# Four-bit rounding: the addend moved from two VectorE operations to two ScalarE passes, with shorter scales and one engine for the scale product

## The diff under test

VectorE's two operations for `big` go. ScalarE makes it from the clamped `a`: a Square with a factor, rounded to bf16 as it is written, then an Identity with a bias. The scales take six small operations in place of eight. VectorE makes both halves of the scale product, GpSimd none. The turned product `hqT` lies in memory of spent tiles.

```diff
+BEND = (2.0 ** 23 / 12.0) ** 0.5
+LIFT = 5.5 * 2.0 ** 20
+LEAST_STEP, STEP = FP8_LEAST * (1.0 + 2.0 ** -10), 2.0 ** 20 - 4.0
...
     def scales(self, dve, m, sixth):
-        st.done(dve.tensor_scalar(amax, amax, 1.0 / FP4_MAX, gscale, ALU.mult, ALU.mult))
-        st.done(dve.tensor_scalar(amax, amax, FP8_MAX, 0.0, ALU.min, ALU.max))
-        st.done(dve.tensor_scalar(power.bitcast(I32), amax.bitcast(I32), POWER, None, ALU.bitwise_and))
-        st.done(dve.tensor_scalar(step, power, FP8_LEAST, 1.5 * 2.0 ** 20, ALU.max, ALU.mult))
+        st.done(dve.tensor_scalar(amax, amax, sixth, FP8_MAX, ALU.mult, ALU.min))
+        st.done(dve.tensor_scalar(step, amax, LEAST_STEP, STEP, ALU.max, ALU.mult))
         st.done(dve.tensor_tensor(sc8, amax, step, ALU.add))
...
     def spread(self, dve, m, x, gscale):
...
-        st.done(dve.tensor_scalar(a, a, FP4_MAX, -FP4_MAX, ALU.min, ALU.max))
-        st.done(dve.tensor_scalar(big.bitcast(I32), a.bitcast(I32), POWER, None, ALU.bitwise_and))
-        dve.tensor_scalar(big, big, 1.0, 1.5 * 2.0 ** 22, ALU.max, ALU.mult).then_inc(self.split_done, 1)
+        dve.tensor_scalar(a, a, FP4_MAX, -FP4_MAX, ALU.min, ALU.max).then_inc(self.split_done, 1)
+
+    def magic(self, act, m):
+        act.wait_ge(self.split_done, m + 1)
+        k = len(self.pieces)
+        for at in self.pieces:
+            act.activation(self.bent[:, at], self.a[:, at], ACT.Square, scale=BEND).then_inc(self.bent_ready, 1)
+        for n, at in enumerate(self.pieces):
+            act.wait_ge(self.bent_ready, m * k + n + 1)
+            act.activation(self.big[:, at], self.bent[:, at], ACT.Identity, bias=self.core.lift[:, 0:1]).then_inc(self.lifted, 1)
 
     def round(self, pool, m):
-        pool.wait_ge(self.split_done, m + 1)
         k = len(self.pieces)
-        for at in self.pieces:
+        for n, at in enumerate(self.pieces):
+            pool.wait_ge(self.lifted, m * k + n + 1)
             pool.tensor_tensor(self.a[:, at], self.a[:, at], self.big[:, at], ALU.add).then_inc(self.added, 1)
...
 # stage_l3_xattn, ScalarE
                     heads(t)
+                    if t > TC and t % TC == 0:
+                        ahead.magic(act, t // TC - 2)
+                ahead.magic(act, NC - 2)
 # stage_l3_xattn, GpSimd
-                    if t > TC and t % TC == 0:
+                    if t > TC + 1 and t % TC == 1:
                         ahead.round(pool, t // TC - 2)
...
 # stage_l3_ffn, ScalarE
                         gate(n + 1)
+                    fh[n % 2].magic(act, n // 2)
+                    if n == 2:
+                        late.magic(act, NC - 1)
                     if n:
                         down(n - 1)
 # stage_l3_ffn, GpSimd
                     fh[u].round(pool, c)
-                    finish_second(n)
 # stage_l3_ffn, VectorE
                 def finish_h(n):
...
-                    fh[n % 2].finish_piece(dve, n // 2, hq[n % 2][:].rearrange("p i k n -> p (i k n)"), 0).then_inc(hq_ready, 1)
+                    for piece in range(HALF):
+                        fh[n % 2].finish_piece(dve, n // 2, hq[n % 2][:].rearrange("p i k n -> p (i k n)"), piece).then_inc(hq_ready, 1)
```

More of the change, by code:

```diff
@@ L95, in __init__ @@
         self.eps = self.sb("eps_column", [P, 1])
+        self.lift = self.sb("fp4_lift", [P, 1])
+        self.fp4_sixth = self.sb("fp4_sixth", [P, 2])
         self.rows = self.sb("bias_rows", [1, NROWS])
@@ L222, in _ @@
                 pool.memset(core.eps[:], EPS)
+                pool.memset(core.lift[:], LIFT)
                 pool.memset(core.zero[:], 0.0)
@@ L3393, in on_vector @@
             st.done(dve.reciprocal(alpha[:], alpha[:]))
+            for n, given in enumerate(("s_in", "s_down")):
+                st.done(dve.tensor_scalar(core.fp4_sixth[:, n:n + 1], self.w(given), 1.0 / FP4_MAX, 0.0, ALU.mult, ALU.max))
     PIECES = 18
@@ L3415, with __init__ @@
 class Fp4Blocks:
-    STEPS = 12
-    def __init__(self, s, name, n, small=None):
-        self.nb = n // BLOCK
+    STEPS = 8
+    def __init__(self, core, s, name, n, small=None):
+        self.core, self.nb = core, n // BLOCK
         if small is None:
-            small = s.sb(f"{name}_small", [P, 3, self.nb])
-        self.amax, self.power, self.least = (small[:, k, 0:self.nb] for k in range(3))
+            small = s.sb(f"{name}_small", [P, 2, self.nb])
+        self.amax, self.least = (small[:, k, 0:self.nb] for k in range(2))
         self.step, self.sc8, self.inv = (s.sb(f"{name}_{x}", [P, self.nb]) for x in ("step", "sc8", "inv"))
-        self.a, self.big = s.sb(f"{name}_a", [P, n]), s.sb(f"{name}_big", [P, n])
-        self.steps, self.split_done, self.added, self.rounded = (
-            s.sem(f"{name}_{x}") for x in ("steps", "split_done", "added", "rounded"))
+        self.a, self.bent, self.big = s.sb(f"{name}_a", [P, n]), s.sb(f"{name}_bent", [P, n], BF16), s.sb(f"{name}_big", [P, n])
+        self.steps, self.split_done, self.bent_ready, self.lifted, self.added, self.rounded = (
+            s.sem(f"{name}_{x}") for x in ("steps", "split_done", "bent_ready", "lifted", "added", "rounded"))
         self.pieces = [slice(at, at + CH) for at in range(0, n, CH)]
@@ L3437, in across, with split @@
         return wide(ap[:].unsqueeze(2), [P, self.nb, BLOCK])
-    def split(self, dve, m, x, gscale):
+    def split(self, dve, m, x, gscale, sixth):
         self.peaks(dve, m, x)
-        self.scales(dve, m, gscale)
+        self.scales(dve, m, sixth)
         self.spread(dve, m, x, gscale)
@@ L3446, in peaks, with scales @@
         st.done(dve.tensor_reduce(self.amax, self.blocks(x), AX.X, ALU.max, apply_absolute_value=True))
-    def scales(self, dve, m, gscale):
+    def scales(self, dve, m, sixth):
         st = Steps(dve, self.steps, m * self.STEPS + 1)
-        amax, power, least, step, sc8, inv = self.amax, self.power, self.least, self.step[:], self.sc8[:], self.inv[:]
-        st.done(dve.tensor_scalar(amax, amax, 1.0 / FP4_MAX, gscale, ALU.mult, ALU.mult))
-        st.done(dve.tensor_scalar(amax, amax, FP8_MAX, 0.0, ALU.min, ALU.max))
-        st.done(dve.tensor_scalar(power.bitcast(I32), amax.bitcast(I32), POWER, None, ALU.bitwise_and))
-        st.done(dve.tensor_scalar(step, power, FP8_LEAST, 1.5 * 2.0 ** 20, ALU.max, ALU.mult))
+        amax, least, step, sc8, inv = self.amax, self.least, self.step[:], self.sc8[:], self.inv[:]
+        st.done(dve.tensor_scalar(amax, amax, sixth, FP8_MAX, ALU.mult, ALU.min))
+        st.done(dve.tensor_scalar(step, amax, LEAST_STEP, STEP, ALU.max, ALU.mult))
         st.done(dve.tensor_tensor(sc8, amax, step, ALU.add))
@@ L3460, in spread, with round @@
     def spread(self, dve, m, x, gscale):
-        st = Steps(dve, self.steps, m * self.STEPS + 9)
-        a, big = self.a[:], self.big[:]
+        st = Steps(dve, self.steps, m * self.STEPS + 7)
+        a = self.a[:]
         st.done(dve.scalar_tensor_tensor(self.blocks(a), self.blocks(x), gscale, self.across(self.inv), ALU.mult, ALU.mult))
-        st.done(dve.tensor_scalar(a, a, FP4_MAX, -FP4_MAX, ALU.min, ALU.max))
-        st.done(dve.tensor_scalar(big.bitcast(I32), a.bitcast(I32), POWER, None, ALU.bitwise_and))
-        dve.tensor_scalar(big, big, 1.0, 1.5 * 2.0 ** 22, ALU.max, ALU.mult).then_inc(self.split_done, 1)
-    def round(self, pool, m):
-        pool.wait_ge(self.split_done, m + 1)
+        dve.tensor_scalar(a, a, FP4_MAX, -FP4_MAX, ALU.min, ALU.max).then_inc(self.split_done, 1)
+    def magic(self, act, m):
+        act.wait_ge(self.split_done, m + 1)
         k = len(self.pieces)
         for at in self.pieces:
+            act.activation(self.bent[:, at], self.a[:, at], ACT.Square, scale=BEND).then_inc(self.bent_ready, 1)
+        for n, at in enumerate(self.pieces):
+            act.wait_ge(self.bent_ready, m * k + n + 1)
+            act.activation(self.big[:, at], self.bent[:, at], ACT.Identity, bias=self.core.lift[:, 0:1]).then_inc(self.lifted, 1)
+    def round(self, pool, m):
+        k = len(self.pieces)
+        for n, at in enumerate(self.pieces):
+            pool.wait_ge(self.lifted, m * k + n + 1)
             pool.tensor_tensor(self.a[:, at], self.a[:, at], self.big[:, at], ALU.add).then_inc(self.added, 1)
@@ L3496, in __init__ @@
         self.x = core.stream
-        self.fx = Fp4Blocks(s, "x", CH)
+        self.fx = Fp4Blocks(core, s, "x", CH)
         self.xn = s.sb("x_xn", [P, TC, D])
@@ L3531, in scales @@
     def scales(self, dve, c):
-        self.fx.scales(dve, c - self.first, self.core.w("l3f", "s_in"))
+        self.fx.scales(dve, c - self.first, self.core.fp4_sixth[:, 0:1])
     def spread(self, dve, c):
@@ L3537, in spread, with magic @@
         self.fx.spread(dve, c - self.first, self.flat(), self.core.w("l3f", "s_in"))
+    def magic(self, act, c):
+        self.fx.magic(act, c - self.first)
     def round(self, pool, c):
@@ L3561, in stage_l3_ffn @@
     with Scratch(core, "l3fb") as s:
-        small = s.ps("p_small", [P, 3, HALF * F // BLOCK])
```

(19 more changed lines are left out.)

## What the kernel has to compute

```python
def fake_quant_nvfp4(x, global_scale):
    xb = x.reshape(sh[:-1] + (sh[-1] // BLOCK, BLOCK))          # BLOCK = 16
    amax = jnp.max(jnp.abs(xb), axis=-1, keepdims=True)
    sc = jnp.clip(amax / FP4_MAX * global_scale, 0.0, FP8_MAX)   # 6.0, 448.0
    sc8 = sc.astype(jnp.float8_e4m3fn).astype(jnp.float32)
    dq = sc8 / global_scale
    safe_dq = jnp.where(dq == 0.0, 1.0, dq)
    a = jnp.clip(jnp.abs(xb) / safe_dq, 0.0, FP4_MAX)
    q = jnp.sign(xb) * _FP4_VALS[jnp.digitize(a, _FP4_MIDS)]     # 0 .5 1 1.5 2 3 4 6
    return (q * dq).reshape(sh)

gate_out = nvfp4_linear(x, gate_w, s_in[0])                      # 128 -> 512
up_out = nvfp4_linear(x, up_w, s_in[0])
hidden = jax.nn.silu(gate_out) * up_out
return nvfp4_linear(hidden, down_w, s_in_down[0])                # 512 -> 128
```

## Baseline

| what | value |
|---|---|
| time, median of 3 runs | 1084.75 us |
| the profiled execution: time, span | 1083.48 us, 1081.8 us |
| busy in the span: PE, DVE, ACT, POOL | 731.1, 758.2, 423.0, 382.4 us |
| 960 to 980 us: PE, DVE, ACT, POOL busy of 20 us | 4.17, 15.43, 5.09, 5.98 |
| 980 to 1000 us | 5.65, 19.10, 3.76, 6.34 |
| 1000 to 1020 us | 3.99, 19.17, 2.97, 8.89 |
| 1020 to 1040 us | 8.00, 17.45, 4.92, 13.20 |
| 1040 to 1060 us | 5.74, 17.27, 3.83, 11.05 |

### Its profile

How to read it: one execution, slowest core, us unless ns; L and a number is a source line. 1 busy time by engine, 2 the same in 40 slices (tenths; PEclk the granted TensorE clock), 3 DMA queues, 4 the chain that set the end, 5 groups by cost and what they waited for, 6 DMA issues and landing times. The chain is left out here.

```text
span 1081.8 us, 21737 instructions
## 1 busy us (share of the span) xinstructions
PE 731.1 (68%) x7905; PEld 530.0 (49%) x7915; DVE 758.2 (70%) x2378; ACT 423.0 (39%) x815; POOL 382.4 (35%) x478
## 2 busy tenths in 40 slices
PE   4788499366675849345599877876879999742222
PEld 2565244245453637323599624423569888730111
DVE  4789658789997346665488456584536889869985
ACT  3788452143332344232123244354445445421111
POOL 3544599533334231037244300000002232224554
PEclk9899699655555869555799968896989999965555
DMA  8500000011100041011644400000000000000000
GB/s 291 217 2 2 1 1 1 0 50 54 55 5 1 2 80 17 1 50 50 178 153 157 131 14 1 1 1 1 0 2 3 2 3 3 3 1 0 10 10 20
DMA packets 23419, 42.56 MB, mean 39 GB/s; under 512 B 2658, under 2 KB 13507, under 8 KB 22580
## 3 DMA queue, kind: packets, MB, share of 16 engines
q1 hardware_dynamic: 21044, 36.50, 10.2%
q0 software_dynamic: 2272, 4.69, 1.4%
HBM read 22.56 MB, written 8.40 MB: 29 GB/s over the span
## 5 line engine op out<-in xcount | busy, mean ns | idle before, releaser
L3154 POOL TENSOR_TENSOR l3x_probs<-l3x_E,l3x_inv 128x1024 f32<-128x1024 f32 x16 | 32.3, 2019 | 146.4 <-DVE l3x_inv L3196 146.4
L2105 POOL DMA_INDIRECT moe_replies<-l1gb_inbox x39 | 38.1, 977 | 56.6 <-DVE l1gb_inbox L2254 52.3
L2205 ACT ACTIVATE l1gb_hidden<-l1gb_hidden 128x512 f32<-128x512 f32 x39 | 24.6, 630 | 75.0 <-DVE l1gb_hidden L2240 71.0
L2151 PE MATMUL l1gb_p_h<-l1gb_xT,l1gb_w_now 128*128 128x128 f32 x312 | 44.7, 288 | 6.5 <-issue 5.1
L685 POOL TENSOR_TENSOR l0x_kspread<-l0x_kT,l0x_groupmask 128x512 f32<-128x512 f32 x32 | 32.7, 1042 | 43.2 <-ACT l0x_kT L609 43.1
L968 PE MATMUL l0f_p_h<-l0f_hpad,l0f_taps 128*128 128x512 f32 x96 | 43.2, 596 | 3.2 <-DVE l0f_hpad L1030 3.2
L2151 PEld LDWEIGHTS l1gb_p_h<-l1gb_xT,l1gb_w_now 128*128 128x128 f32 x312 | 39.5, 199 | 10.6 <-issue 9.1
L3472 POOL TENSOR_TENSOR l3fb_h_a<-l3fb_h_a,l3fb_h_big 128x512 f32<-128x512 f32 x16 | 22.6, 1434 | 60.1 <-DVE l3fb_h_big L3466 60.1
L3607 PE MATMUL l3fb_p_h<-identity_bf,l3fb_hq 128*128 128x128 bf16 x64 | 8.3, 310 | 52.7 <-DVE l3fb_hq L3486 49.6
L2160 PE MATMUL l1gb_p_y<-params_l1w,l1gb_hidden 128*128 x312 | 41.2, 276 | 0.7 <-ACT l1gb_hidden L2205 0.7
L2240 DVE TENSOR_TENSOR l1gb_hidden<-l1gb_p_h,params_l1g 128x512 f32<-128x512 f32 x39 | 26.8, 688 | 19.4 <-issue 11.8
(11 more groups left out here) (721 smaller groups left out, 2403.4 us busy)
## 6 DMA issues: line engine op xcount, KB each, us to landing
l1gb_w_now<-params_l1w SPq DMA_DIRECT2D x39, 256.0 KB, 2.3
params_l1w<-in_l1w SPq DMA_DIRECT2D x2, 2048.0 KB, 12.2
l_toeplitz<-s4d_lags SPq DMA_DIRECT2D x64, 64.0 KB
moe_slots<-l1f_blank SPq DMA_DIRECT2D x1, 2535.0 KB, 15.7
l1gb_inbox<-moe_slots SPq DMA_DIRECT2D x9, 260.0 KB, 4.9
params_l3x<-in_l3x SPq DMA_DIRECT2D x1, 2048.0 KB, 22.3
l1g_rows<-moe_replies SPq DMA_DIRECT2D x8, 256.0 KB, 5.3
params_l2x<-in_l2x SPq DMA_DIRECT2D x1, 1028.5 KB, 16.1
```

What stands on the lines that cost most here:

```text
L2105: pool.indirect_dma_start(moe.replies[:, :], bass.IndirectOffsetOnAxis(inbox[:, j, D:D + 1].bitcast(I32), 0), outbox[:, j, :], None).then_ ...
L2151: last = pe.matmul(p_h[j % 2][:, k * P:(k + 1) * P], w1_now[j % AHEAD][:, k * P:(k + 1) * P], xT[j % 2][:], start=True, stop=True)
L3154: pool.tensor_tensor(Pn[:], E[:], wide(inv[:].rearrange("p a j -> p j a").unsqueeze(3), [P, J, 2, S]), ALU.mult)\
```

## Forecast, written ahead of the run

The prediction took VectorE to set the last stage's pace. Its terms, 8.4 + 0.5 + 1 - 1.4, sum to about 8.5 us saved, giving 1076 us, with 1069 to 1084 us as the range.

## Measured

New time over old: 0.9849, so faster.

The changed kernel took 1067.95 us, the median of 4 runs (1064.65 to 1071.53), against 1085.51 us for four runs of the kernel before (1080.24 to 1086.76): 17.6 us less, a ratio of 0.9849 (95% interval 0.9803 to 0.9895).

The account below looks back on a forecast made before the run.

Parts of the forecast that it names:

- the pairs: Last stage: about 1.2 us net less VectorE work per pair, 8.4 us over seven pairs, and about 0.5 us in the last.
- the end of the attention stage: VectorE already waits 2.72 us for the rounding there; ScalarE's passes queue behind the last heads copy, charged 1.4 us.
- The late chunk: Rounding of the last chunk's input, during the last stage: savings and ScalarE detour about cancel, or gain 1 us.
- Waiting for GpSimd: Last-stage pairs: 7.4 us from clamp to rounded values against about 8 us until VectorE asks, so little new waiting.
- the milder rival: VectorE waits half a microsecond a pair for GpSimd, leaving about 1080 us; no separate chance given.
- The strongest way to be slower: Square outside Silu's activation table: two 1.28 us loads a pair on the rounding's path, about 1092 us; slower given 0.11.

## Review

### Why the prediction was right in its direction and short in its size

**The main cause.** VectorE's queue sets the time of the last stage (its waits there add up to 11.8 us before and 13.7 us after), and the stretch from its first product to the end got shorter by 16.65 us, from 118.2 to 101.55 us. Undoing the change in steps divides this up. With the smaller scales and both halves of the scale product on VectorE, but the addend still made there and GpSimd starting at once, the stretch was 118.65 us: no gain. With GpSimd made to wait for ScalarE on top of that, 115.1 us: 3.5 us less, in one execution of each (the times, 1083.55 and 1082.97 us, do not tell these two apart). With the addend's operations then off VectorE, the change itself, 101.55 us: a further 13.6 us, of which their durations explain about 12.5 us (an estimate: eight pairs at 1.45 us and 0.9 us for the last chunk's input). The addend's move carries the gain, and part of it is that GpSimd now starts about 1.9 us later and leaves VectorE alone for so long: with that gap filled by adds that nobody reads, the changed kernel took 1078.31 us in place of 1067.95 us. How many us go to each part depends on the order in which they are undone. Against the forecast's terms: the pairs gave 9.9 us (forecast 8.9), the last chunk's input 6.8 us (at most 1), the end of the attention stage nothing (a loss of 1.4), together 16.65 us of the 17.6 us (8.5).

**The pairs: right.** The prediction took 1.2 us a pair off VectorE, 8.4 us over seven pairs, and 0.5 us in the last, 8.9 us in all. With the late chunk's rounding left out of both kernels, the stretch fell by 9.9 us (98.4 to 88.5 us). The prices held: the two addend groups, 5.6 us each, went, and the second half of the scale product added 5.6 us (6.7 to 12.3 us). But that last price holds only behind the ScalarE passes: with the addend put back on VectorE and GpSimd starting at once the scale product took 17.9 us.

**The late chunk: the term that was mis-sized.** The prediction let "the late chunk's savings and its ScalarE detour about cancel, or gain 1 us". It gained 6.8 us: with that chunk's rounding left out the stretch was 19.8 us shorter before the change and 13.0 us shorter after it. Its VectorE operations, summed from the rows, fell from 22.2 to 14.2 us. About 3.2 us of this are four operations that no longer exist, two of which had cost 1.2 us each; the rest is operations that stayed and no longer met GpSimd's adds. The normalisation of its four tiles took 3.98 us before and 1.11 us after, its last product 1.75 and 0.68 us:

```profile
988.62 3.98 DVE L3521 TENSOR_SCALAR l3fb_x_xn<-x,x_mean_var,x_rstd 128x128 f32<-128x128 f32 x4
1022.29 1.75 DVE L3479 TENSOR_TENSOR l_xq<-l3fb_x_a,l3fb_x_sc 128x512 bf16<-128x512 f32 x1
```

```profile
986.36 1.11 DVE L3537 TENSOR_SCALAR l3fb_x_xn<-x,x_mean_var,x_rstd 128x128 f32<-128x128 f32 x4
1014.33 0.68 DVE L3495 TENSOR_TENSOR l_xq<-l3fb_x_a,l3fb_x_sc 128x512 bf16<-128x512 f32 x1
```

Some of it was given back, as the prediction had it: VectorE now waits 2.12 us for the first chunk's output, because ScalarE's copy for it queues behind the late chunk's addend.

```profile
1004.19 0.72 ACT L3482 ACTIVATE l3fb_x_big<-l3fb_x_bent,fp_lift 128x512 f32<-128x512 bf16 x1
1004.82 0.99 ACT L3665 COPY last_values<-l3fb_p_h 128x1024 bf16<-128x1024 bf16 x1
1006.94 1.12 DVE L3715 SCALAR_TENSOR_TENSOR x<-l3fb_p_y,fp_alpha,x 128x128 f32<-128x128 f32 x4 [2.12 <-PE l3fb_p_y L3633]
```

The rows that would have told were in the trace of before: 1.2 us for an operation on 32 columns whose like on 64 columns took 0.23 us. The prediction took durations from the rows and did not ask why two rows of one line differed. The two differ in where their tile lies, too: the late chunk's small tile is in SBUF, the pairs' (`p_small`) in PSUM, and the pairs' tensor_scalar operations on it took 0.22 to 0.29 us in every pair of every kernel here, also while GpSimd was adding (0.29 us at 1017.62 us after the change). Whether the late chunk's scales would escape the meetings in PSUM was not run.

**Why they differ.** VectorE's operations with both inputs in SBUF, and its tensor_scalar operations from SBUF to SBUF, took up to 1.1 us longer when a GpSimd add was running (1.25 us in place of 0.17 us for four columns, 1.75 in place of 0.68 us for the late chunk's last product); the product h, with one input in PSUM, took 1.40 to 1.41 us for its two halves in every pair of every kernel here. The Trainium skill, page "SBUF — State Buffer", section "Who interferes with whom", says so: VectorE and GpSimd share one pair of SBUF ports, an exclusive lock that a VectorE instruction needs when it has two SBUF inputs or runs in a two-port mode, and "issue order, not op shape, decides who blocks". The traces agree: in one pair of the kernel with the addend put back on VectorE, the scale product, issued 0.16 us before GpSimd's add, took 2.35 us for its two halves and held the adds to 3.32 us; with GpSimd made to wait they took 1.29 and 2.49 us. When GpSimd's gap was filled with adds that nobody reads, the stretch rose by 10.85 us, to 112.4 us, with VectorE's program unchanged.

**A later start is not enough by itself.** In the kernel before, with the same wait put on GpSimd and nothing taken away, the stretch stayed at 118.3 us: with five operations a pair GpSimd then ended inside VectorE's next split, whose clamp took 1.43 us in place of 0.69 us in the fifth pair. The change also takes GpSimd's half of the scale product away. How much of the gain needs that was not run by itself.

**The end of the attention stage: roughly right in size, not seen in the sum.** The prediction charged 1.4 us for ScalarE's passes there. From the normalisation of the third chunk to the first product of the last stage the kernel before took 26.19 us and the changed kernel 26.21 us, so the charge does not show. TensorE's clock differed between these two executions, though. The stretches of 2 us (start and end, length, busy us and instructions of PE, PEld, DVE, ACT, POOL, then the granted clock) before:

```profile
952.00:954.00 2.00, 1.88 (x64) 1.83 (x64) 1.58 (x4) 0.00 (x0) 0.24 (x1) 0.50 0.00 0
954.00:956.00 2.00, 0.88 (x13) 0.77 (x10) 0.00 (x0) 1.01 (x1) 1.92 (x2) 0.50 0.00 0
```

and after:

```profile
952.00:954.00 2.00, 1.24 (x10) 0.87 (x9) 1.68 (x6) 0.59 (x1) 0.45 (x1) 1.00 0.00 0
954.00:956.00 2.00, 1.16 (x64) 1.02 (x64) 0.88 (x2) 0.78 (x1) 0.00 (x0) 1.00 0.00 0
```

The granted clock was 0.50, which is 1.2 GHz, where after the change it was 1.00, 2.4 GHz; the 64 matmuls of the last attention product took 1.99 us at the one and 1.16 us at the other. In the changed kernel the clock had been at 0.50 earlier, from 946 to 950 us, and was back by then; why the two differ stays open. Where the last attention product ran at the same clock in both, the passes do cost: at 1.2 GHz the kernel before and two others without them took 26.13 to 26.19 us, one with them 26.76 us; at 2.4 GHz the changed kernel and another with them took 26.21 and 26.19 us, and one without them, the addend put back on VectorE, 25.04 us. That is 0.6 to 1.2 us net of the operations that VectorE lost, from single executions; with those operations kept, the passes cost 1.95 us (25.04 to 26.99 us). The forecast did not count on the clock, so it is by luck that this charge came out at nothing in the profiles compared.

**Waiting for GpSimd: right.** The prediction expected little new waiting, 7.4 us of rounding (its terms, 1.8 and 5.4 us, add up to 7.2) against 8 us of other work, estimated from a pair of 9.1 us (the shortest in the trace of before took 9.82 us). In the last pair it took 6.8 us from the clamp to the rounded values; in the others VectorE asked for them 8.5 us or more after the clamp. Of the eight pairs VectorE waited for GpSimd only in the last, 4.5 us in place of 3.7 us, so the milder rival, half a microsecond of such waiting in every pair, did not happen either.

**The strongest way to be slower, two table loads a pair because Square and Silu lie in different activation tables: did not happen.** The last stage has one table load of 1.28 us, before and after. The Trainium skill, page "ScalarE activation tables: per-element evaluation and per-set limits", section "What a function is on this engine", says that two functions in one set need no switch; the trace agrees for Silu, Square, Identity and Copy.

### What to carry to other kernels

Before pricing a change on VectorE, compare the rows of one line on different tiles. Here a small operation that cost as much as a whole GpSimd add was waiting for it, and then the order in which the two engines start can be worth almost as much as the work: filling GpSimd's gap cost 10.85 us, taking the addend off VectorE gave 13.6 us. Count a move of work off GpSimd or VectorE together with when each engine will next touch SBUF: here two of the change's three parts, the smaller scales and the scale product on one engine, brought nothing (118.65 against 118.2 us) without the third, which also delays GpSimd. The operations with an operand in PSUM, the product h, the pairs' tensor_scalar operations and the output, were not held up by GpSimd in any run here.

### What the runs showed of the hardware that was not expected

- Two adds on an idle GpSimd, read by nobody and waited for by nobody but GpSimd, cost 10.85 us of the stretch over seven pairs (10.4 us of the time).
- VectorE's operations on SBUF alternated with GpSimd's adds where both had a queue: in the timeline before, four operations on 32 columns took 1.18 to 1.25 us each, beside four adds of 1.24 to 1.43 us each on average.
- ScalarE's Identity from bf16 to float32 took 706 ns for 512 columns, its Square from float32 to bf16 621 ns.
